# Half a one-hot product per unit, and large dense sets in six pieces, in a DLRM tower kernel

## Chip, cores and metric

The kernel runs on one core of one Trainium2 chip. The metric is the device time of one execution in microseconds (us). The profile is one execution, taken by the hardware profiler; its times are us unless marked ns. Engines: PE is TensorE's matmuls, PEld its weight loads, DVE is VectorE, ACT is ScalarE, POOL is GpSimd, SP is SyncE, which here only issues DMAs. "L409" is line 409 of the kernel file.

## The reference

For each of 512 samples, 32 embedding rows of 256 numbers are looked up, one from each of 32 tables (1000, 1250 or 12500 rows). All pairs of the 32 rows are multiplied (496 dot products), 16 dense numbers are appended, and three layers follow.

```python
e = jnp.stack([tbl_0[ids[:, 0]], ..., tbl_31[ids[:, 31]]], axis=1)      # 512 x 32 x 256
dots = jnp.einsum('bnd,bmd->bnm', e, e)
z = dots[:, iu, ju]                       # pairs i < j: 512 x 496
h = jnp.concatenate([z, dense_ctx], axis=1)
h = jnp.maximum(h @ W_top1 + b_top1, 0.0) # 512
h = jnp.maximum(h @ W_top2 + b_top2, 0.0) # 256
y = h @ W_top3                            # 512 x 1
```

## The kernel before

The samples are worked on in 32 units of 16. A unit's 512 rows (16 samples x 32 fields) are four parts of 128 rows. POOL gathers each part by one indirect DMA (L265) into `emb`, a ring of eight units, and waits for PE's transposes of the unit eight before (L259). Eight fields whose tables have 1000 rows are the last part of a unit. For units 16 to 31 that part isn't gathered: the rows are made by a product of the table with a one-hot matrix, for all 256 samples at once, table by table, while units 0 to 15 run. So units 0 to 15 have four gathers and later ones three; one part of unit 30 comes row by row through 128 small DMAs of SP (L246).

For a unit PE transposes each part in two halves of 128 columns (L501, `embT_ps`); ACT and DVE each copy one half to `embT` (L208); PE then computes the unit's dot products ("gram", L518, 64 instructions of 32 columns), one unit behind the transposes. After four units DVE and ACT copy the dots from `gram_ps` to `dots` (L201, `place_dots`, four copies of each of four strips; a group of four units is a "spread").

A table's product ("pick", L522 to L538) has two halves of 16 matmuls, one for each 128 columns of the table. Its operands are made so: SP loads the table into one of three `raw` buffers (`load_table`, L218; the loads of table 3 and later stand between groups of 16 row loads and wait until `high` and `low` of the table three before are done). ACT rounds it to `high` (L288), DVE subtracts to get `low` (L409, one instruction of 128 x 2048), each of two buffers. DVE compares the ids with the row numbers to make eight one-hots (L418), in one buffer, so those of a table wait for the whole product before it (L416). A table's two halves are done in one unit, at the units 2, 4, 6, 8, 10, 12, 14 and 15 (`PICK_AT`): the first between the transposes of the parts 0, 1 and those of the parts 2, 3, the second after them. Each half has a PSUM bank of its own (`mlp_ps`), evicted by DVE and by ACT (L214).

The dense layers run in six sets: three large ones of eight units (128 samples), and sets of 4, 2 and 2 units. A large set runs as a whole in units 9, 17 and 25: layer 1 (L557, 64 instructions) in the middle of the unit's transposes, layers 2 (L599) and 3 (L607) after them; DVE and ACT clip two column blocks each (L310, L441). The three small sets are done by strips: dots as the weights (L571), the result copied to `part_sb`, then turned round by a product with stacked identities (L586), then layers 2 and 3. They use the same two banks of `mlp_ps`, but the last set, which uses those of `embT_ps`. After unit 31's gram nothing is left but these sets.

The order on each engine is written out by hand; each engine runs its list in order, and semaphores join them. The lists are the loops over `u` at L332 (ACT), L454 (DVE) and L613 (PE). SP's list begins with the ids, table 0, the ids of single rows, the dense inputs, the ids for the one-hots, the tables 1 and 2, eight loads of first-layer weights (L235) and one of the second layer's (L236), then table 3 and the row loads.

Of the kernel before, what the change touches and what calls it, by code (L numbers as in the profile page):

```python
# [2 lines left out]
FIELDS = 32  # L3
# [29 lines left out]
PICK_AT = {u: f for f, u in enumerate((2, 4, 6, 8, 10, 12, 14, 15))}  # L33
PICKS_UNTIL = (4, 8, 8, 8, 8, 8)
RAW = 3
# [4 lines left out]
STRIPPED = (3, 4, 5)  # L40

PLACE_AT = [[k for k, (first, n) in enumerate(SPREADS) if first + n - 1 == u] for u in range(UNITS)]
PLACE_REST_AT = [[k for k, (first, n) in enumerate(SPREADS) if first + n - (0 if n == 4 else 1) == u]
                 for u in range(UNITS)]
# [18 lines left out]
def build_program(nc, tables, ids, single_ids, picked_ids, slot_rows, picked_tables, dense_t, w1_in, b1_in, w2_in, b2_in, w3_in, y_out):  # L63
# [10 lines left out]
    with ExitStack() as ctx:  # L74
# [23 lines left out]
        onehot = sbuf("onehot", [P, ROWS_EACH, PICKED_N], fp32r)  # L98
# [41 lines left out]
        pick_dve = sem("pick_dve")  # L140
# [25 lines left out]


        own = [[ps[:, :, :].rearrange("d g s -> d (g s)") for ps in embT_ps[r]] for r in range(2)]
        shared = [ps[:, :] for ps in mlp_ps]

        def banks(b, stage):
            if b < len(BATCHES) - 1:
                return shared
            return own[1] if stage == "h1" else own[0]

        def part_ps(b, h):
            return banks(b, "part")[h][:, 0:HIDDEN1 // 2]

        def h1_ps(b, m):
            n = UNIT * BATCHES[b][1]  # L180
            return banks(b, "h1")[m // 2][:, n * (m % 2):n * (m % 2 + 1)]

        def h2_ps(b, m):
            return banks(b, "h2")[m][:, 0:UNIT * BATCHES[b][1]]

        def y_ps(b, first, n):
            return banks(b, "y")[0][0:1, first:first + n]
# [22 lines left out]
        def pick_ps(c):  # L210
            return shared[c][:, 0:PICKED_N]

        def evict_pick(copy, f, c, *args):
            return copy(pickedT[:, c, :, f], pick_ps(c), *args)  # L214
# [56 lines left out]
        def _(act):  # L271
# [19 lines left out]
            def take_pick(f):  # L291
                act.wait_ge(pick_done, CHUNKS * f + 2)
                evict_pick(act.activation, f, 1, ACT.Copy).then_inc(pick_act, 1)

            def place_dots(k, t):
                first, n = SPREADS[k]
                act.wait_ge(gram_done, first + n)
                for q in range(STRIPS):
                    last = spread(act.activation, k, t, q, ACT.Copy)
                if t == 1:  # L300
                    last.then_inc(dots_act, 1)

            def take_part(b):
                act.wait_ge(part_done, 2 * (b - STRIPPED[0]) + 1)
                act.activation(part_sb[:, 0:HIDDEN1 // 2], part_ps(b, 0), ACT.Copy).then_inc(part_act, 1)

            def clip_h1(b):
                act.wait_ge(h1_done, 2 * b + 1)
                for m in (0, 1):
                    last = act.activation(h1T[:, m, 0:UNIT * BATCHES[b][1]], h1_ps(b, m), ACT.Relu,  # L310
                                          bias=b1[:, m:m + 1])
                last.then_inc(h1_act, 1)

            def clip_h2(b):
                n = UNIT * BATCHES[b][1]
                act.wait_ge(h2_done, 2 * b + 1)
                act.activation(h2T[:, 0, 0:n], h2_ps(b, 0), ACT.Relu, bias=b2[:, 0:1]).then_inc(h2_act, 1)
# [14 lines left out]
            for u in range(UNITS):  # L332
                if u == 29:
                    take_part(3)
                take_embT(u)
                if u in PICK_AT:
                    take_pick(PICK_AT[u])
                if u == 30:
                    clip_h2(3)
                    take_y(3)  # L340
                for k in PLACE_AT[u]:
                    place_dots(k, 0)
                if u in PICK_AT and PICK_AT[u] + 1 < len(PICKED):
                    split_table(PICK_AT[u] + 1)
                if u in (9, 17, 25):
                    clip_h2(u // 8 - 1)
                    take_y(u // 8 - 1)
                for k in PLACE_REST_AT[u]:
                    place_dots(k, 1)
                if u in (8, 16, 24):  # L350
                    clip_h1(u // 8 - 1)
                if u == 29:
                    clip_h1(3)
                if u == 30:
                    take_part(4)
            clip_h1(4)
            clip_h2(4)
# [7 lines left out]
        def _(dve):  # L365
# [26 lines left out]
            def take_embT(u):  # L392
                if u >= HELD:
                    dve.wait_ge(gram_done, u - HELD + 1)
                if u >= PICKED_UNIT:
                    dve.wait_ge(pick_dve, len(PICKED))
                    dve.wait_ge(pick_act, len(PICKED))
# [6 lines left out]
            def split_table(f):  # L404

                if f >= SPLIT:
                    dve.wait_ge(pick_done, CHUNKS * (f - SPLIT + 1))
                dve.wait_ge(high_done, f + 1)
                dve.tensor_tensor(low[:, f % SPLIT, :, :], raw[:, f % RAW, :, :],  # L409
                                  high[:, f % SPLIT, :, :].bitcast(fp32), ALU.subtract).then_inc(low_done, 1)  # L410

            def one_hots(f):

                dve.wait_ge(picked_here if f == 0 else picked_rest_here, 16)
                if f >= 1:
                    dve.wait_ge(pick_done, CHUNKS * f)  # L416
                for s in range(ROWS_EACH):
                    dve.tensor_scalar(onehot[:, s, :], picked_sb[:, f, :],  # L418
# [3 lines left out]
            def take_pick(f):  # L422
                dve.wait_ge(pick_done, CHUNKS * f + 1)
                evict_pick(dve.tensor_copy, f, 0).then_inc(pick_dve, 1)

            def place_dots(k, t):
                first, n = SPREADS[k]
                dve.wait_ge(gram_done, first + n)
                for q in range(STRIPS):
                    last = spread(dve.tensor_copy, k, t, q)  # L430
# [285 lines left out]
```

## Time and profile before

| | us |
|---|---|
| median of three runs (228.03 to 230.18) | 229.95 |
| the profiled execution, as timed | 231.78 |
| its span in the trace | 230.0 |
| mean granted clock of TensorE, as a share of 2.4 GHz | 0.846 |

The span is the time from the first to the last recorded instruction of the profiled execution; the rows further down count from its start. A granted clock of 1.00 is 2.4 GHz, of 0.50 is 1.2 GHz; a value between them is a mean over a stretch that has both. Idle time of an engine is put down to what ended last of the things that it waited for ("issue" where the profile shows nothing).

### The profile page before, as it was taken

How to read it: one execution, taken by the hardware profiler on the slowest of the kernel's cores; microseconds unless marked ns; L12 is line 12 of the kernel's file. 1: busy time of each engine (PE TensorE's matmuls, PEld its weight loads, DVE VectorE, ACT ScalarE, POOL GpSimd, SP SyncE). 2: the span in 40 equal slices, each digit the busy share in tenths (PEclk: the TensorE clock that was granted, in tenths of full speed). 3: DMA queues.
4: the chain of work that ended last, by engine and by line, in shares of the span. 5: the costliest groups of instructions: out<-in, count | busy, mean ns of one | idle time of the engine just before them, and what ended most of it. 6: DMA issues, size and time to landing. Idle time of an engine off the chain costs nothing.

```text
span 230.0 us, 7074 instructions
## 1 busy us (share of the span) xinstructions
PE 165.3 (72%) x2960; PEld 143.1 (62%) x2960; DVE 95.1 (41%) x242; ACT 64.7 (28%) x160; POOL 116.6 (51%) x116
## 2 busy tenths in 40 slices
PE   0253974939748598939677678994959985958696
PEld 0231954929648596929576668974839964655465
DVE  1561165491655306472836352235360225143401
ACT  0231151341514212341605051124150224134412
POOL 4787777777777778776744063167772000000000
PEclk9999996785958799997959797998597998875877
DMA  4799995737347333732312022033332000000000
GB/s 69 269 351 396 379 395 172 263 97 270 111 129 254 98 114 102 260 106 71 93 51 69 4 71 72 0 83 106 113 101 68 0 3 3 3 0 3 4 0 0
DMA packets 9124, 27.34 MB, mean 119 GB/s; under 512 B 2819, under 2 KB 3204, under 8 KB 8069
## 3 DMA queue, kind: packets, MB, share of 16 engines
q0 software_dynamic: 5328, 14.56, 20.4%
q1 hardware_dynamic: 3332, 12.33, 15.0%
q8 instruction: 23, 0.38, 0.7%
q14 instruction: 9, 0.07, 0.1%
q10 hardware_dynamic: 432, 0.00, 0.1%
HBM read 26.88 MB, written 0.00 MB: 117 GB/s over the span
## 4 chain that ended last, share of the span: by engine, by line
PE 55%; DVE 24%; POOL 8%; issue 7%; DMA 4%; ACT 2%; DVEq 0%; ACTq 0%
PE mlp_ps L535 17%; PE mlp_ps L557 12%; POOL emb L265 8%; PE gram_ps L518 7%; DVE low L409 7%; PE embT_ps L501 7%; DVE onehot L418 6%; DVE dots L201 6%; PE mlp_ps L599 4%; DVE embT L208 3%; PE mlp_ps L571 3%; DMA emb<-in_tables,rows 3%; PE embT_ps L571 2%; ACT dots L201 1%; DMA ids_sb<-in_ids 1%
## 5 line engine op out<-in xcount | busy, mean ns | idle before, releaser
L265 POOL DMA_INDIRECT emb<-in_tables,rows x111 | 116.1, 1046 | 56.6 <-issue 31.1
L535 PE MATMUL mlp_ps<-onehot,high 128*128 128x256 f32 x128 | 42.7, 356 | 17.4 <-DVE low L409 17.4
L501 PE MATMUL embT_ps<-ident,emb 128*128 128x128 f32 x222 | 40.8, 317 | 15.4 <-DMA emb<-in_tables,rows 15.4
L535 PEld LDWEIGHTS mlp_ps<-onehot,high 128*128 128x128 f32 x128 | 32.1, 251 | 18.2 <-DVE low L409 18.1
L208 DVE COPY embT<-embT_ps 128x512 f32<-128x512 f32 (+1 forms) x32 | 19.9, 622 | 56.9 <-PE embT_ps L501 56.8
L518 PE MATMUL gram_ps<-embT 128*32 128x32 f32 x2048 | 29.8, 209 | 19.0 <-DVE embT L208 15.3
L208 ACT ACTIVATE embT<-embT_ps 128x512 f32<-128x512 f32 (+1 forms) x32 | 17.4, 542 | 86.7 <-PE embT_ps L501 86.6
L518 PEld LDWEIGHTS gram_ps<-embT 128*32 128x32 f32 x2048 | 24.8, 120 | 27.1 <-DVE embT L208 19.4
L501 PEld LDWEIGHTS embT_ps<-ident,emb 128*128 128x128 f32 x222 | 28.7, 160 | 20.0 <-issue 15.2
L535 PE MATMUL mlp_ps<-onehot,low 128*128 128x256 f32 x128 | 40.3, 337 | 0.0
L535 PEld LDWEIGHTS mlp_ps<-onehot,low 128*128 128x128 f32 x128 | 32.2, 252 | 0.0
L557 PE MATMUL mlp_ps<-dots,w 128*128 128x128 f32 x192 | 26.7, 310 | 3.8 <-DVE dots L201 3.8
L557 PEld LDWEIGHTS mlp_ps<-dots,w 128*128 128x128 f32 x192 | 26.2, 225 | 4.3 <-issue 3.2
L201 DVE COPY dots<-gram_ps 32x112 f32<-32x112 f32 (+5 forms) x80 | 20.9, 261 | 17.9 <-PE gram_ps L518 16.9
L201 ACT ACTIVATE dots<-gram_ps 32x112 f32<-32x112 f32 (+5 forms) x80 | 19.4, 242 | 17.4 <-PE gram_ps L518 16.4
L418 DVE TENSOR_SCALAR onehot<-picked_sb,slot_row 128x256 fp32r<-128x256 int32 x64 | 20.1, 384 | 5.7 <-PE mlp_ps L535 5.7
L409 DVE TENSOR_TENSOR low<-raw,high 128x2048 fp32r<-128x2048 f32 x8 | 18.3, 2288 | 0.6 <-ACT high L288 0.6
L288 ACT ACTIVATE high<-raw 128x2048 fp32r<-128x2048 f32 x8 | 15.4, 1929 | 0.0
L599 PE MATMUL mlp_ps<-h1T,w 128*128 128x128 f32 (+2 forms) x80 | 12.1, 309 | 4.6 <-ACT h1T L310 4.5
L599 PEld LDWEIGHTS mlp_ps<-h1T,w 128*128 128x128 f32 x80 | 11.2, 219 | 5.2 <-ACT h1T L310 4.8
L441 DVE TENSOR_SCALAR h1T<-mlp_ps,b 128x128 f32<-128x128 f32 (+2 forms) x10 | 2.7, 313 | 27.5 <-PE mlp_ps L557 27.4
L214 ACT ACTIVATE pickedT<-mlp_ps 128x256 f32<-128x256 f32 x8 | 5.2, 645 | 11.4 <-PE mlp_ps L535 11.4
(43 smaller groups left out, 58.6 us busy)
## 6 DMA issues: line engine op xcount, KB each, us to landing
raw<-in_tables SPq DMA_DIRECT2D x8, 1024.0 KB, 6.7
w<-in_w SPq DMA_DIRECT2D x8, 256.0 KB
emb_single<-in_tables SPq DMA_DIRECT2D x128, 1.0 KB
emb<-in_tables,rows POOLq DMA_INDIRECT x111, 3.8
picked_sb<-in_picked_ids SPq DMA_DIRECT2D x1, 896.0 KB, 4.8
w<-in_w SPq DMA_DIRECT2D x1, 512.0 KB, 14.9
picked_sb<-in_picked_ids SPq DMA_DIRECT2D x1, 128.0 KB, 5.6
ids_sb<-in_ids SPq DMA_DIRECT2D x1, 68.0 KB, 2.0
```

The costliest lines, as they stand in the source:

```text
L201: return copy(dst, src.rearrange("i g j -> i j g"), *args)
L208: return copy(dst, src, *args)
L265: pool.indirect_dma_start(emb[:, u % RING, g, :], None, tables, bass.IndirectOffsetOnAxis(rows[:, g, u:u + 1], 0),).then_inc(emb_here[u % ...
L288: act.activation(high[:, f % SPLIT, :, :], raw[:, f % RAW, :, :], ACT.Copy).then_inc(high_done, 1)
L409: dve.tensor_tensor(low[:, f % SPLIT, :, :], raw[:, f % RAW, :, :], high[:, f % SPLIT, :, :].bitcast(fp32), ALU.subtract).then_inc(low_don ...
L418: dve.tensor_scalar(onehot[:, s, :], picked_sb[:, f, :], float(PICKED_ROWS - 1), slot_row[:, s:s + 1], ALU.min, ALU.is_equal).then_inc(one ...
L501: last = pe.transpose(embT_ps[u % 2][c][:, g, :], src[:, P * c:P * (c + 1)], ident[:, :])
L518: last = pe.matmul(gram_ps[k % 2][FIELDS * t:FIELDS * (t + 1), slot, :], e, e, start=(c == 0), stop=(c == CHUNKS - 1))
L535: last = pe.matmul(pick_ps(c), part[:, f % SPLIT, s, P * c:P * (c + 1)], onehot[:, s, :], start=(s == 0 and n == 0), stop=(s == ROWS_EACH ...
L557: last = pe.matmul(h1_ps(b, m), w1[:, j, P * m:P * (m + 1)], dots[:, j, columns(b)], start=(j == 0), stop=(j == JO - 1))
L571: last = pe.matmul(part_ps(b, h)[n * t:n * (t + 1), :], dots[:, j + t, columns(b)], w1[:, j + t, half * h:half * (h + 1)], start=(j == 0), ...
L599: last = pe.matmul(h2_ps(b, m), w2[:, c, P * m:P * (m + 1)], h1T[:, c, 0:n], start=(c == 0), stop=(c == M1 - 1))
```

## The change

Half a product runs in each of the units 0 to 15, after the gram. The one-hots get a second buffer, and `raw` has two buffers instead of three. `low` is made by four instructions of 128 x 512. Both halves use one bank (`mlp_ps[1]`), and ACT evicts both. The large dense sets use the other bank (`mlp_ps[0]`), and each is cut into six pieces, one per unit: four of layer 1 (16 instructions each), layer 2, layer 3. Set 0 runs in units 10 to 15, set 1 in 18 to 23, set 2 in 26 to 30 (layers 2 and 3 both in unit 30). ACT clips all of their blocks. The dots of a spread are placed by ACT and DVE in two halves, in the two units that follow it. PE does all transposes of a unit at a stretch. Set 3's strips are 512 columns wide instead of twice 256, sets 4 and 5 use the banks of `embT_ps`, and the order of the last unit is another. The core of the diff:

```diff
-PICK_AT = {u: f for f, u in enumerate((2, 4, 6, 8, 10, 12, 14, 15))}
-RAW = 3
+RAW = 2
+DENSE_SETS = 3
+PLACE = {}
+for n_ in range(6):
+    PLACE.setdefault(4 * n_ + 4, []).append((n_, 0))
+    PLACE.setdefault(4 * n_ + 5, []).append((n_, 1))
+PLACE[28] = [(6, 0), (6, 1)]
+PLACE[30] = [(7, 0), (7, 1)]
+PIECES = {8 * b_ + 10 + n_: (b_, n_) for b_ in range(DENSE_SETS) for n_ in range(6)}
...
-        onehot = sbuf("onehot", [P, ROWS_EACH, PICKED_N], fp32r)
+        onehot = sbuf("onehot", [P, SPLIT, ROWS_EACH, PICKED_N], fp32r)
...
+        def banks(b):
+            if b < DENSE_SETS:
+                return [mlp_ps[0], mlp_ps[0]]
+            return [mlp_ps[1], mlp_ps[1]] if b == DENSE_SETS else own[b - DENSE_SETS - 1]
...
-        def pick_ps(c):
-            return shared[c][:, 0:PICKED_N]
+        def pick_ps():
+            return mlp_ps[1][:, 0:PICKED_N]
...
@@ ACT
+            def take_pick(f, c):
+                act.wait_ge(pick_done, CHUNKS * f + c + 1)
+                evict_pick(act.activation, f, c, ACT.Copy).then_inc(pick_act, 1)
...
@@ ACT, the list
             split_table(0)
-            for u in range(UNITS):
...
+            for u in range(UNITS - 1):
+                take_embT(u)
+                for k, half in PLACE.get(u, ()):
+                    place_dots(k, half)
+                if u < PICKED_UNIT:
+                    f, c = divmod(u, CHUNKS)
+                    if c == 0 and f + 1 < len(PICKED):
+                        split_table(f + 1)
+                    take_pick(f, c)
+                if u in PIECES and u < UNITS - 2:
+                    b, n = PIECES[u]
+                    if n < M1:
+                        clip_piece(b, n)
+                    elif n == M1:
+                        clip_h2(b)
+                    else:
+                        take_y(b)
                 if u == 29:
                     take_part(3)
...
+            clip_h2(2)
+            clip_h1(3)
+            take_y(2)
+            place_dots(8, 0)
+            place_dots(8, 1)
+            clip_h2(3)
+            take_y(3)
+            take_part(4)
+            take_embT(UNITS - 1)
             clip_h1(4)
+            place_dots(9, 0)
+            place_dots(9, 1)
             clip_h2(4)
...
@@ DVE, split_table
-                dve.tensor_tensor(low[:, f % SPLIT, :, :], raw[:, f % RAW, :, :],
-                                  high[:, f % SPLIT, :, :].bitcast(fp32), ALU.subtract).then_inc(low_done, 1)
+                for s in range(0, ROWS_EACH, 2):
+                    last = dve.tensor_tensor(low[:, f % SPLIT, s:s + 2, :], raw[:, f % RAW, s:s + 2, :],
+                                             high[:, f % SPLIT, s:s + 2, :].bitcast(fp32), ALU.subtract)
+                last.then_inc(low_done, 1)
...
@@ DVE, one_hots
-                if f >= 1:
-                    dve.wait_ge(pick_done, CHUNKS * f)
+                if f >= SPLIT:
+                    dve.wait_ge(pick_done, CHUNKS * (f - SPLIT + 1))
...
@@ DVE, the list
+            for u in range(UNITS - 1):
+                take_embT(u)
+                for k, half in PLACE.get(u, ()):
+                    place_dots(k, half)
+                if u < PICKED_UNIT - 2:
+                    f, c = divmod(u, CHUNKS)
+                    (one_hots, split_table)[c](f + 1)
+            place_dots(8, 0)
+            place_dots(8, 1)
+            take_part(4)
+            take_embT(UNITS - 1)
             clip_h1(4)
+            place_dots(9, 0)
+            place_dots(9, 1)
             clip_h2(4)
...
@@ PE, pick
-                if f >= 1:
-                    pe.wait_ge((pick_dve, pick_act)[c], f)
+                if CHUNKS * f + c >= 1:
+                    pe.wait_ge(pick_act, CHUNKS * f + c)
...
+            def layer1_piece(b, m):
+                if m == 0:
+                    dots_here(b)
+                    if b >= 1:
+                        pe.wait_ge(y_ready, b)
+                else:
+                    pe.wait_ge(h1_act, M1 * b + m)
+                for j in range(JO):
+                    last = pe.matmul(h1_ps(b, m), w1[:, j, P * m:P * (m + 1)], dots[:, j, columns(b)],
+                                     start=(j == 0), stop=(j == JO - 1))
+                last.then_inc(h1_done, 1)
...
@@ PE, layer1_strips
+                if b == DENSE_SETS:
+                    pe.wait_ge(pick_act, CHUNKS * len(PICKED))
+                    for j in range(0, JO, strips):
+                        for t in range(strips):
+                            last = pe.matmul(mlp_ps[1][n * t:n * (t + 1), :], dots[:, j + t, columns(b)],
+                                             w1[:, j + t, :], start=(j == 0), stop=(j == JO - strips))
+                    last.then_inc(part_done, 1)
+                    return
...
@@ PE, the list
+            for u in range(UNITS - 1):
+                transposes(u, range(gathered_parts(u)))
+                if u >= 1:
+                    gram(u - 1)
+                if u < PICKED_UNIT:
+                    pick(*divmod(u, CHUNKS))
...
+                if u in PIECES:
+                    b, n = PIECES[u]
+                    if n < M1:
+                        layer1_piece(b, n)
+                    elif n == M1:
+                        layer2(b)
+                    else:
+                        layer3(b)
                 if u == 29:
                     layer1_strips(3)
                 if u == 30:
                     gather_strips(3)
+                    layer3(2)
             u = UNITS - 1
             transposes(u, (0,))
             gram(u - 1)
+            layer2(3)
             transposes(u, (1,))
+            layer3(3)
             layer1_strips(4)
             transposes(u, (2,))
             gather_strips(4)
```

## Rows read from the trace of the kernel before

**Rows 1.** The page: busy time of each engine, its share of the span, and instructions.

```profile
PE 165.3 (72%) x2960; PEld 143.1 (62%) x2960; DVE 95.1 (41%) x242; ACT 64.7 (28%) x160; POOL 116.6 (51%) x116
```

**Rows 2.** The list of waits: engine, line, releaser, total us, times, longest us.

```profile
POOL emb L265 <- PE embT_ps L501: 23.7, 8, 8.6
...
PEld mlp_ps L535 <- DVE low L409: 18.1, 6, 3.9
```

**Rows 3.** The chain that ended last in order of time: start us, us, what.

```profile
49.38 2.21 DVE low L409
51.63 3.78 PE mlp_ps L535 x16
...
58.62 1.99 DVE onehot L418 x7
...
64.14 2.30 DVE low L409
...
94.21 1.93 PE mlp_ps L535 x16
```

**Rows 4.** Timeline of POOL: start us, us, engine, line, operation, idle before it.

```profile
4.78 0.95 POOL L265 DMA_INDIRECT emb<-in_tables,rows  x1 [0.30 <-issue]
...
13.54 2.75 POOL L265 DMA_INDIRECT emb<-in_tables,rows  x1 [0.30 <-issue]
...
114.87 2.87 POOL L265 DMA_INDIRECT emb<-in_tables,rows  x1 [0.30 <-issue]
```

**Rows 5.** Timeline of DVE, the operations at line 409.

```profile
13.16 2.29 DVE L409 TENSOR_TENSOR low<-raw,high 128x2048 fp32r<-128x2048 f32 x1 [0.55 <-ACT high L288]
...
114.64 2.28 DVE L409 TENSOR_TENSOR low<-raw,high 128x2048 fp32r<-128x2048 f32 x1
```

**Rows 6.** The page's costliest groups: busy us, mean ns, idle before and its releaser.

```profile
L265 POOL DMA_INDIRECT emb<-in_tables,rows x111 | 116.1, 1046 | 56.6 <-issue 31.1
...
L288 ACT ACTIVATE high<-raw 128x2048 fp32r<-128x2048 f32 x8 | 15.4, 1929 | 0.0
...
L214 ACT ACTIVATE pickedT<-mlp_ps 128x256 f32<-128x256 f32 x8 | 5.2, 645 | 11.4 <-PE mlp_ps L535 11.4
```

**Rows 7.** Windows: us, busy of PE, PEld, DVE, ACT, POOL, granted clock, DMA.

```profile
86.00:100.00 14.00, 12.15 (x253) 10.57 (x250) 8.06 (x16) 4.81 (x8) 10.94 (x11) 1.00 0.49 167
...
160.00:166.00 6.00, 5.87 (x192) 4.95 (x196) 2.91 (x9) 1.46 (x4) 4.48 (x6) 0.50 0.37 108
```

**Rows 8.** Line 265, gathers issued from 148 to 180 us: landing counted from issue.

```profile
DMA to landing us min/median/max: 2.7/2.8/3.9
```

**Rows 9.** Line 222, the table load issued at 19.9 us: landing counted from issue.

```profile
DMA to landing us min/median/max: 17.1/17.1/17.1
```

**Rows 10.** Timeline of SP's queue: sixteen loads of single rows.

```profile
21.66 7.49 SPq L246 DMA_DIRECT2D emb_single<-in_tables  x16
```

**Rows 11.** Timeline of PE in short units after unit 16.

```profile
153.67 0.75 PE L518 MATMUL gram_ps<-embT 128*32 128x32 f32 x64 [0.23 <-DVE embT L208]
154.36 0.88 PE L501 MATMUL embT_ps<-ident,emb 128*128 128x128 f32 x6
...
162.44 1.44 PE L518 MATMUL gram_ps<-embT 128*32 128x32 f32 x64
163.82 1.54 PE L501 MATMUL embT_ps<-ident,emb 128*128 128x128 f32 x6
```

**Rows 12.** Windows inside the first dense set, line 557: PE, PEld busy, granted clock.

```profile
79.00:80.00 1.00, 1.00 (x7) 1.00 (x7) 0.50 0.43 131
...
83.00:84.00 1.00, 1.00 (x11) 1.00 (x11) 1.00 0.40 123
```

**Rows 13.** Timeline of the last 36 us: strips of set 3, two layers 2.

```profile
194.41 4.86 PE L571 MATMUL mlp_ps<-w,dots 128*64 128x256 f32 x32 [0.28 <-DVE dots L201]
...
204.01 3.68 PE L599 MATMUL mlp_ps<-h1T,w 128*128 128x64 f32 x16 [2.40 <-ACT h1T L310]
...
218.81 1.97 PE L599 MATMUL mlp_ps<-h1T,w 128*128 128x32 f32 x16 [2.14 <-ACT h1T L310]
```

More of the change, by code:

```diff
@@ L139, in build_program @@
         pick_done = sem("pick_done")
-        pick_dve = sem("pick_dve")
         pick_act = sem("pick_act")
@@ L298, in place_dots, with clip, clip_piece @@
                 for q in range(STRIPS):
[L299 to L300 removed]
+                    last = spread(act.activation, k, half, q, ACT.Copy)
+                if half == 1:
                     last.then_inc(dots_act, 1)
             def take_part(b):
[L304 to L305 removed]
+                if b == DENSE_SETS:
+                    act.wait_ge(part_done, 1)
+                    act.activation(part_sb[:, :], mlp_ps[1][:, :], ACT.Copy).then_inc(part_act, 1)
+                else:
+                    act.wait_ge(part_done, 2 * (b - DENSE_SETS))
+                    act.activation(part_sb[:, 0:HIDDEN1 // 2], part_ps(b, 0), ACT.Copy).then_inc(part_act, 1)
+            def clip(b, m):
+                return act.activation(h1T[:, m, 0:UNIT * BATCHES[b][1]], h1_ps(b, m), ACT.Relu,
+                                      bias=b1[:, m:m + 1])
+            def clip_piece(b, m):
+                act.wait_ge(h1_done, M1 * b + m + 1)
+                clip(b, m).then_inc(h1_act, 1)
             def clip_h1(b):
[L308 to L311, printed above, removed]
+                act.wait_ge(h1_done, M1 * DENSE_SETS + (1 if b == DENSE_SETS else 2 * (b - DENSE_SETS)))
+                for m in range(M1 if b == DENSE_SETS else 2):
+                    last = clip(b, m)
                 last.then_inc(h1_act, 1)
@@ L315, in clip_h2 @@
                 n = UNIT * BATCHES[b][1]
-                act.wait_ge(h2_done, 2 * b + 1)
-                act.activation(h2T[:, 0, 0:n], h2_ps(b, 0), ACT.Relu, bias=b2[:, 0:1]).then_inc(h2_act, 1)
+                act.wait_ge(h2_done, b + 1 if b <= DENSE_SETS else 2 * b - DENSE_SETS)
+                for m in range(M2 if b <= DENSE_SETS else 1):
+                    last = act.activation(h2T[:, m, 0:n], h2_ps(b, m), ACT.Relu, bias=b2[:, m:m + 1])
+                last.then_inc(h2_act, 1)
             def take_y(b):
@@ L611, in _ @@
             pe.wait_ge(ident_ready, 1)
-            transposes(0, (0, 1, 2, 3))
-            for u in range(1, UNITS - 1):
-                transposes(u, (0, 1))
-                gram(u - 1)
-                if u in PICK_AT:
-                    pick(PICK_AT[u], 0)
-                if u == 9:
+            for u in range(UNITS - 1):
[4 more added lines that the diff above has]
+                    pick(*divmod(u, CHUNKS))
+                if u == 10:
                     pe.wait_ge(dense_here, 16)
```

163 lines of the change are left out of this document (43 added, 120 removed).

## The prediction

> **What bounds the kernel now.** I read the share of each engine first, then the list of waits, then the chain that ended last in order of time, and the timelines of POOL and DVE. The first shows that no engine is full: PE is busy for 165.3 of 230.0 us, DVE for 95.1, ACT for 64.7, POOL for 116.6 [rows 1]. So waits decide, and they come in two sorts. PE's weight loads of the one-hot product wait 18.1 us in six waits for DVE's `low`, and POOL's gathers wait 23.7 us in eight waits for PE's transposes, because the ring of eight units is full [rows 2]. The chain shows the loop that makes both: `low` (2.2 us), then the first half product (3.78), then the second, then the eight one-hots of the next table, which must wait until the product has let go of the only one-hot buffer, then dots, then `low` again: from 49.38 to 64.14, 14.76 us for one table [rows 3]. Two units go through in that time, while POOL needs 4 x 1.25 = 5.0 us to issue the gathers of a unit [rows 4], 10.0 for two. From unit 8 on POOL therefore runs into its ring, and PE gets its work late. What the gathers lose there stands behind the last of them as serial work of PE.
>
> One thing more stands in the timeline of POOL. A gather takes 0.95 us, but seven take 2 to 2.9; the first (13.54, 2.75 us) and the last (114.87, 2.87) stand here [rows 4]. Each began while DVE ran `low`, and ended some 0.8 us after it: 13.16 + 2.29 = 15.45 against 16.29, and 114.64 + 2.28 = 116.92 against 117.74 [rows 5]. Over all gathers that is 116.1 - 111 x 0.95 = 10.7 us [rows 6].
>
> **Part by part.** *The product.* 256 products, 64 one-hot instructions and 16 evictions of a half product stay as they were; they are only put elsewhere. With two one-hot buffers, DVE makes table f+1's one-hots in unit 2f and its `low` in unit 2f+1, while PE does table f. DVE and ACT have room: the stretch 86 to 100 us holds one table's whole work and more, with 8.06 us of DVE and 4.81 of ACT [rows 7], against 10.0 us of gathers for two units. The 18.1 us of waiting for `low` go, and what is late next is the gather.
>
> *The added wait.* Both halves now share one bank, so each half product waits for ACT's eviction of the one before (0.65 us [rows 6]). Behind it on PE are the dense piece and the next unit's transposes. Between two halves PE has eight transposes and a gram, about 1.9 us, so I take 0; if ACT is late by the whole of a `high` (1.93 us [rows 6]) just then, it costs up to 0.7 us a unit, 16 x 0.7 = 11 us, which the slack below mostly takes.
>
> *`low` in four pieces.* DVE's time for it is not on the path any more. For the gathers it matters: a gather that finds DVE in a piece waits for at most a quarter of `low`, some 0.6 us, on average 0.3, and in 2.4 us about 1.6 gathers ask, so 0.5 us a table, 8 x 0.5 = 4 us in place of 10.7. The bounds are 0 and 10.7. The rows say that the gather waits for the instruction that runs, so I take 4. The Trainium skill, page "SBUF — State Buffer", section "Who interferes with whom", says that a `tensor_tensor` shares only the read interface with GpSimd and infers that descriptor generation needs the write one; by that a gather would not wait for `low` at all, the seven long gathers would have another cause, and the pieces would change nothing (the second rival). The trace disagrees in all seven cases with its ends 0.8 us after `low`.
>
> *When the gathers end.* The second starts at 4.78 [rows 4]. Units 0 to 29 have 64 + 42 = 106, so the last of unit 29 starts at 4.78 + 104 x 1.25 + 4 = 138.8, if the ring never blocks, and lands 2.8 us later, the median late in the run [rows 8]: 141.6.
>
> *Does PE keep up?* The start is worse than now. With two raw buffers instead of three, table 2 goes to SP's queue behind nine weight loads, where table 3 stood; that one needed 17.1 us from 19.9 on [rows 9], so table 2 lands at 37. ACT then needs 1.93 for `high`, DVE 2.29 for `low` (41.3), and ACT's eviction of table 1's first half, queued behind that `high`, comes at 39.6. PE's unit 3 ends at 39.6 + 3.78 = 43.4 and unit 4 at 47.3. Later tables are asked for in time: SP issues sixteen row loads (7.5 us [rows 10]) between two of them, and a buffer has 20 us.
>
> From then on, at the full clock: a unit has a gram (0.75) and six transposes (0.88) [rows 11], with eight 1.17; a half product is 1.93 [rows 3]; a dense piece is 16 instructions at 11 a us, 1.45 us (at half clock 7 a us, 2.29) [rows 12]. Units 5 to 9: 5 x 3.85 = 19.3, so 66.6. Units 10 to 15: 6 x 5.30 = 31.8, so 98.4. Units 16 to 25: 10 x 1.63, four pieces, one layer 2 (1.97) and one layer 3 (four instructions at 11 a us, 0.4), 24.5, so 122.9. The last gather of unit 26 lands at 4.78 + 95 x 1.25 + 4 + 2.8 = 130.3. PE has some 7 us in hand there and POOL sets the pace: the start costs nothing at the end. If that cover goes, each us that PE is slower beyond 7 is paid in full.
>
> *The dense sets.* Their 192 + 48 instructions stay. They leave three solid stretches of 9 us and go into units where PE would wait for a gather (3.08 us of work against 3.75 of gathers). All their clips go to ACT, one or two a unit, beside idle time. Dots are placed in two halves a unit apart, with the same number of copies. Cost 0; bounds 0 to 3 us, if a piece waits for dots of the unit before.
>
> *The end.* From 141.6: two transposes, gram, last piece 0.3 + 0.75 + 1.45 = 144.1; the strips of set 3 as they were, 4.86 [rows 13], though in 16 wide instructions instead of 32: 149.0 (16 x 512 columns alone are 3.4 us at 2.4 GHz and 6.8 at 1.2). From there to the end it is 230.0 - 199.3 = 30.7 now. Layer 2 and 3 of the third large set come in (1.97 + 0.4). They fill the wait of 2.40 ahead of set 3's layer 2, and the reordered last unit takes set 4's clips ahead of the dots, which removes the wait of 2.14 [rows 13]: 30.7 + 2.4 - 2.4 - 2.1 = 28.6. Sum 177.6. To it I add 3 us for the clock: one drop to 1.2 GHz as that of 160 to 166 (granted 0.50) [rows 7] close to the end, when no slack is left to make it good. That is 180.6 of span. The profiled execution was 231.78 for 230.0 of span, and the median of the runs 229.95, so span and median run are equal to a tenth: 180.6.
>
> **The rivals.** *PE at half clock.* A PE that waits a little in every unit may lose its clock. For it: 160 to 166 was at 0.50 in just such a stretch of short units; against it, 86 to 100 was at 1.00 with PE busy 12.15 of 14 us [rows 7]. At half clock a gram is 1.44 and six transposes 1.54 [rows 11], so units cost 2.05 + 1.44 + 3.78 = 7.3, with a piece 9.6, after unit 16 3.0 and 5.3. If half of the units fall, u26 starts at 122.9 + 30 = 153, and the end is 153 + 16.7 + 4.9 + 28.6 = 203. If all do: 47.3 + 36.4 + 57.4 + 41.7 + 21.1 + 4.9 + 28.6 = 237, slower than before. A PE that never waits would end at 122.9 + 12.3 + 4.9 + 28.6 = 168.7 at full clock, and 68.7 later at half, so it passes 230 when nine tenths of its units are at 1.2 GHz. The Trainium skill's page "TensorE: Matmul & The Clock Gate", section "A second HAM failure mode: psum-queue depth-cycling", tells of such a kernel, which went to and fro between the levels because PE idled briefly between groups; it speaks for this rival. Against it a PE at half clock has no gaps left (7.3 us of work against 5.0 of gathers), and the trace shows that a full PE gets its clock back, inside a dense set from 7 to 11 instructions a us [rows 12].
>
> *Gathers wait as before.* If DVE's four pieces follow each other so closely that POOL does not get in, 10.7 us stay instead of 4: 187.3.
>
> *The product doesn't come earlier.* If `low` stays the last to arrive, six tables at 14.76 from 41.3 give 129.9, then 24.5, 12.3, 4.9 and 28.6: 200. DVE's 8.06 us a table speak against it.
>
> **How the numbers follow.** The forecast, 174 to 187 by its own bounds, gets 0.62; gathers as before (187) 0.14; half of the clock (203) 0.10; the product late (200) 0.03; all at half clock (237) 0.04; the rest, mainly below 172, 0.07. So the time is 180.6, and the range 172 to 200, which leaves out the slowest cases and the fast rest. Faster by over 1%, about what a measurement of this kernel can tell from no change, is 0.94, within it 0.02, slower 0.04.
>
> **What would show it.** The waits of PE for `low` gone from the list after the first units; POOL never waiting for PE's transposes; the last gather's start near 145; no gather above 1.6 us; PE waiting for gathers in units 18 to 29; the strips of set 3 starting near 144 to 147; the start held up by table 2 near 37. Wrong would be: long gathers beside the four pieces, a granted clock near 0.5 through most units, or POOL in wait for its ring.

## The result and the profile after

The changed kernel takes 171.31 us (median of four, 170.27 to 173.88) against 230.06 (228.03 to 230.75) in the same stretch of runs: a ratio of 0.744, 95% interval 0.737 to 0.751. The profiled execution took 171.06 us with a span of 169.3. The forecast was 180.6, its range 172 to 200: the direction was right, and the gain of 58.8 us was larger than forecast, by enough to fall just outside the range.

The page of the changed kernel, the busy shares (compare [rows 1]) and the chain by engine:

```profile
PE 141.1 (83%) x2944; PEld 125.3 (74%) x2944; DVE 89.6 (53%) x245; ACT 73.6 (43%) x180; POOL 107.0 (63%) x116
...
POOL 55%; PE 23%; issue 18%; DMA 3%; DVE 0%; ACT 0%; ACTq 0%
```

PE does the same work in 24 us less busy time (16 instructions fewer, as set 3's strips are wider), and the chain that ended last is now POOL's: "issue" is the 0.30 us between two gathers. The list of waits of the changed kernel (engine, line, releaser, total, times, longest), against [rows 2]:

```profile
PE embT_ps L510 <- DMA emb<-in_tables,rows: 13.4, 5, 10.9
...
PEld mlp_ps L541 <- ACT pickedT L220: 7.1, 3, 5.4
...
PEld mlp_ps L541 <- DVE low L434: 5.6, 3, 4.0
...
POOL emb L271 <- PE embT_ps L510: 0.3, 1, 0.3
```

POOL's 23.7 us of waiting for PE fell to 0.3; the waits for `low` fell from 18.1 to 5.6 us, of which 4.0 are the first unit's, and the longest wait for ACT's copy is that of unit 3. PE now waits for gathers: 10.9 of the 13.4 us are the first one, and the other 2.5 stand in units 25 and 26. The timeline of POOL, against [rows 4]:

```profile
23.80 1.42 POOL L271 DMA_INDIRECT emb<-in_tables,rows  x1 [0.30 <-issue]
...
49.41 1.41 POOL L271 DMA_INDIRECT emb<-in_tables,rows  x1 [0.30 <-issue]
...
136.37 0.95 POOL L271 DMA_INDIRECT emb<-in_tables,rows  x1 [0.30 <-issue]
...
142.62 0.95 POOL L271 DMA_INDIRECT emb<-in_tables,rows  x1 [0.30 <-issue]
```

These are the two longest gathers, the last of unit 29, and the last of all. All gathers together lose 106.5 - 111 x 0.95 = 1.1 us [rows 6]. The timeline of PE, first the start, then from unit 26 to the last unit, against [rows 11] and [rows 13]:

```profile
36.82 0.58 PE L541 MATMUL mlp_ps<-onehot,high 128*128 128x256 f32 x1 [5.30 <-ACT pickedT L220]
...
40.40 1.52 PE L510 MATMUL embT_ps<-ident,emb 128*128 128x128 f32 x8
...
127.92 0.69 PE L510 MATMUL embT_ps<-ident,emb 128*128 128x128 f32 x2 [0.63 <-DMA emb<-in_tables,rows]
...
129.55 3.78 PE L563 MATMUL mlp_ps<-dots,w 128*128 128x128 f32 x16
...
134.78 2.05 PE L563 MATMUL mlp_ps<-dots,w 128*128 128x128 f32 x16
...
143.65 3.65 PE L576 MATMUL mlp_ps<-w,dots 128*64 128x512 f32 x16
...
153.15 2.00 PE L613 MATMUL mlp_ps<-h1T,w 128*128 128x64 f32 x16
...
155.98 1.93 PE L584 MATMUL embT_ps<-w,dots 128*32 128x256 f32 x32
...
159.81 1.97 PE L613 MATMUL embT_ps<-h1T,w 128*128 128x32 f32 x16
161.71 1.93 PE L584 MATMUL embT_ps<-w,dots 128*32 128x256 f32 x32
```

The timeline of ACT at the start:

```profile
34.33 1.91 ACT L294 ACTIVATE high<-raw 128x2048 fp32r<-128x2048 f32 x1 [7.00 <-DMA raw<-in_tables]
```

In unit 3 the half product waits 5.30 us for ACT's copy, which stands behind `high` of table 2, and that waited 7.00 us for the table. So unit 4 begins at 40.40. Until 127.92 PE waits for the last gather of unit 26. The piece behind it took 3.78 us at half clock, the next one 2.05. The strips of set 3 begin at 143.65. Behind them nothing is slow any more: set 3's layer 2 took 2.00 us where it took 3.68, and the strips of sets 4 and 5 1.93 each, where the same instructions took this long before:

```profile
211.66 3.01 PE L571 MATMUL mlp_ps<-w,dots 128*32 128x256 f32 x32
...
220.71 3.60 PE L571 MATMUL embT_ps<-w,dots 128*32 128x256 f32 x32
```

The last stretch in windows (us, busy time of PE, PEld, DVE, ACT, POOL, granted clock, DMA), from the start of set 3's strips to the end, first the kernel before, then the changed one:

```profile
194.40:199.30 4.90, 4.89 (x33) 2.85 (x34) 0.00 (x0) 0.38 (x1) 0.00 (x0) 0.75 0.00 0
199.30:212.00 12.70, 9.51 (x172) 7.75 (x176) 5.06 (x21) 4.37 (x19) 0.00 (x0) 0.67 0.01 3
212.00:221.00 9.00, 6.82 (x126) 4.95 (x122) 3.96 (x18) 3.82 (x17) 0.00 (x0) 0.88 0.01 3
221.00:230.00 9.00, 6.91 (x64) 4.57 (x56) 1.16 (x5) 1.56 (x7) 0.00 (x0) 0.69 0.00 0
```

```profile
143.60:147.30 3.70, 3.70 (x19) 1.13 (x18) 0.00 (x0) 0.37 (x1) 0.00 (x0) 1.00 0.13 35
147.30:156.00 8.70, 8.32 (x191) 7.32 (x191) 3.85 (x17) 6.50 (x28) 0.00 (x0) 1.00 0.02 5
156.00:162.00 6.00, 5.98 (x133) 4.93 (x134) 3.20 (x14) 3.21 (x14) 0.00 (x0) 1.00 0.01 3
162.00:169.30 7.30, 5.19 (x64) 4.05 (x56) 1.16 (x5) 1.56 (x7) 0.00 (x0) 0.89 0.00 0
```

Before, PE is busy for 28.1 of 35.6 us at granted clocks of 0.67 to 0.88; after, for 23.2 of 25.7 us at 1.00 (0.89 in the last window, whose end is idle). The idle time fell by 5.0 us, the busy time by 4.9, although layers 2 and 3 of the third large set (2.05 + 0.60 us) came in. Three stretches of the kernel before, in windows of the same form, were at half clock throughout:

```profile
194.40:196.10 1.70, 1.69 (x8) 1.00 (x10) 0.00 (x0) 0.00 (x0) 0.00 (x0) 0.50 0.00 0
204.00:213.50 9.50, 8.70 (x110) 6.45 (x114) 2.50 (x12) 2.39 (x11) 0.00 (x0) 0.50 0.01 2
221.00:224.00 3.00, 3.00 (x32) 1.32 (x25) 0.07 (x1) 0.38 (x1) 0.00 (x0) 0.50 0.00 0
```

PE was busy for 13.4 us in them.

### The profile page after: what moved, and what is told of

It reads as the page before. It is cut to its first block, busy times and chain, and to the rows that moved or that the text cites. A ratio compares the mean times of both kernels' runs of the same rounds, so it can differ in the third digit from the quotient of the medians.

```text
span 169.3 us, 7059 instructions
## 1 busy us (share of the span) xinstructions
PE 141.1 (83%) x2944; PEld 125.3 (74%) x2944; DVE 89.6 (53%) x245; ACT 73.6 (43%) x180; POOL 107.0 (63%) x116
## 4 chain that ended last, share of the span: by engine, by line
POOL 55%; PE 23%; issue 18%; DMA 3%; DVE 0%; ACT 0%; ACTq 0%
POOL emb L271 55%; PE mlp_ps L563 6%; PE gram_ps L527 3%; PE embT_ps L510 3%; PE mlp_ps L613 2%; PE embT_ps L613 2%; PE embT_ps L584 2%; PE mlp_ps L576 2%; DMA emb<-in_tables,rows 2%; DMA ids_sb<-in_ids 1%; PE embT_ps L599 1%; PE mlp_ps L625 1%; PE mlp_ps L599 0%; ACT h2T L335 0%; DVE rows L395 0%
## 5 line engine op out<-in xcount | busy, mean ns | idle before, releaser
L271 POOL DMA_INDIRECT emb<-in_tables,rows x111 | 106.5, 960 | 35.5 <-issue 33.2
L541 PE MATMUL mlp_ps<-onehot,high 128*128 128x256 f32 x128 | 35.8, 313 | 11.8 <-ACT pickedT L220 6.6
L510 PE MATMUL embT_ps<-ident,emb 128*128 128x128 f32 x222 | 33.6, 290 | 13.4 <-DMA emb<-in_tables,rows 13.4
L214 DVE COPY embT<-embT_ps 128x512 f32<-128x512 f32 (+1 forms) x32 | 20.0, 624 | 44.8 <-PE embT_ps L510 44.6
L541 PEld LDWEIGHTS mlp_ps<-onehot,high 128*128 128x128 f32 x128 | 26.5, 207 | 13.1 <-ACT pickedT L220 7.1
L541 PE MATMUL mlp_ps<-onehot,low 128*128 128x256 f32 x128 | 34.0, 299 | 0.0
L541 PEld LDWEIGHTS mlp_ps<-onehot,low 128*128 128x128 f32 x128 | 26.6, 208 | 0.0
L434 DVE TENSOR_TENSOR low<-raw,high 128x512 fp32r<-128x512 f32 x32 | 20.1, 690 | 7.3 <-ACT high L294 7.2
L444 DVE TENSOR_SCALAR onehot<-picked_sb,slot_row 128x256 fp32r<-128x256 int32 x64 | 19.9, 380 | 0.9 <-DMA picked_sb<-in_picked_ids 0.8
L220 ACT ACTIVATE pickedT<-mlp_ps 128x256 f32<-128x256 f32 x16 | 10.2, 638 | 20.0 <-PE mlp_ps L541 20.0
L318 ACT ACTIVATE h1T<-mlp_ps,b 128x128 f32<-128x128 f32 (+1 forms) x16 | 5.3, 352 | 18.5 <-PE mlp_ps L563 18.3
L613 PE MATMUL mlp_ps<-h1T,w 128*128 128x128 f32 (+1 forms) x64 | 8.0, 279 | 0.0
## 6 DMA issues: line engine op xcount, KB each, us to landing
w<-in_w SPq DMA_DIRECT2D x1, 512.0 KB, 13.5
```

The source lines that it names most:

```text
L214: return copy(dst, src, *args)
L220: return copy(pickedT[:, c, :, f], pick_ps(), *args)
L271: pool.indirect_dma_start(emb[:, u % RING, g, :], None, tables, bass.IndirectOffsetOnAxis(rows[:, g, u:u + 1], 0),).then_inc(emb_here[u % ...
L434: last = dve.tensor_tensor(low[:, f % SPLIT, s:s + 2, :], raw[:, f % RAW, s:s + 2, :], high[:, f % SPLIT, s:s + 2, :].bitcast(fp32), ALU.s ...
L444: dve.tensor_scalar(onehot[:, f % SPLIT, s, :], picked_sb[:, f, :], float(PICKED_ROWS - 1), slot_row[:, s:s + 1], ALU.min, ALU.is_equal).t ...
L510: last = pe.transpose(embT_ps[u % 2][c][:, g, :], src[:, P * c:P * (c + 1)], ident[:, :])
```

## The experiments

Each is timed beside the kernel before on one chip; where the runs gave a ratio to it, the interval stands with it. For comparison: the changed kernel has 171.31 us and 0.744 (0.737 to 0.751).

**`low` in one instruction again.**

```diff
-                for s in range(0, ROWS_EACH, 2):
-                    last = dve.tensor_tensor(low[:, f % SPLIT, s:s + 2, :], ...)
-                last.then_inc(low_done, 1)
+                dve.tensor_tensor(low[:, f % SPLIT, :, :], ...).then_inc(low_done, 1)
```

> The changed kernel, with `low` made by one DVE instruction of 128 x 2048 again instead of four. Theory A (a gather waits for the DVE instruction that runs): the long gathers of 2 to 2.9 us come back, seven or eight of them, some 10 us in all against 1.9 now; the gather of unit 26 lands some 8 us later than 127.9, PE waits for it, and the time is 178 to 181 (171.3 now). Theory B (the long gathers have another cause, and the pieces change nothing): no gather over 1.5 us, 171 to 172.

Measured: 181.29 us (179.78 to 183.31), ratio 0.791 (0.781 to 0.801). Its timeline of POOL, and behind it that of DVE:

```profile
13.65 2.81 POOL L271 DMA_INDIRECT emb<-in_tables,rows  x1 [0.30 <-issue]
...
21.86 3.02 POOL L271 DMA_INDIRECT emb<-in_tables,rows  x1 [0.31 <-issue]
...
91.91 2.26 POOL L271 DMA_INDIRECT emb<-in_tables,rows  x1 [0.30 <-issue]
```

```profile
91.06 2.29 DVE L433 TENSOR_TENSOR low<-raw,high 128x2048 fp32r<-128x2048 f32 x1
```

Eight gathers took 1.9 to 3.0 us again. The last of them ended at 91.91 + 2.26 = 94.17, 0.82 us behind the end of `low` at 93.35. PE's waits for gathers rose from 13.4 to 25.4 us. Theory A holds, with a time a little above its 178 to 181: the four pieces are worth 10 us here.

**The same four pieces in the kernel before**, and nothing else changed.

> The kernel before, with `low` in four DVE instructions of 128 x 512 and nothing else. In either theory of the gathers their seven long ones shrink to under 1.5 us. Theory A (in the kernel before POOL waits for its ring anyway, so its gain there turns into longer waits for PE's transposes): 228 to 233 (230.1 before), the wait of POOL for PE up from 23.7 by some 5 to 9 us. Theory B (the gathers were a bound of their own): 220 to 225.

Measured: 232.35 us (230.35 to 232.63), beside 231.53 for the kernel before (224.67 to 232.75). The list of waits of this run:

```profile
POOL emb L265 <- PE embT_ps L503: 33.8, 9, 8.3
```

No gather took over 1.3 us, and the 9.2 us that all gathers together saved (116.1 to 106.9) turned into 10.1 us more of waiting for PE [rows 2]. The same edit is worth nothing where POOL waits for its ring, and 10 us where POOL sets the pace.

**`high` and `low` ahead, in the kernel before.** ACT and DVE make the next table's operands at the start of a product's unit instead of behind the product.

```diff
 # ACT and DVE alike, ahead of the unit's copy
+                if u in PICK_AT and PICK_AT[u] + 1 < len(PICKED):
+                    split_table(PICK_AT[u] + 1)
                 take_embT(u)
...
 # ACT, behind its copy of the product; DVE's two calls of split_table behind it go likewise
-                if u in PICK_AT and PICK_AT[u] + 1 < len(PICKED):
-                    split_table(PICK_AT[u] + 1)
```

> The kernel before, with one thing moved: `high` (ACT) and `low` (DVE) of the next table are made at the start of a product's unit, while PE works on that product, instead of behind it; one one-hot buffer, whole products, whole dense sets and `low` in one instruction as they were. Theory A (the loop came from the order: `low` stood behind the product, the one-hots and the dots on DVE): a table's loop falls from 14.8 us to 10 or 11, eight times, so 200 to 210, with the wait of PE for `low` near 0. Theory B (the single one-hot buffer alone keeps the loop, or PE's other waits take its place): 222 to 230.

Measured: 210.86 us (206.61 to 211.74), beside 230.73 for the kernel before (227.20 to 232.56). The chain in order of time of this run (start, us, what):

```profile
49.38 3.35 PE mlp_ps L533 x16
...
53.16 1.92 PE mlp_ps L533 x16
55.18 1.88 DVE onehot L418 x7
...
57.72 0.60 DVE embT L208
...
59.13 2.10 PE mlp_ps L533 x16
```

From product to product it is 59.13 - 49.38 = 9.75 us, in place of 14.76 [rows 3], and PE has no wait for `low` left, nor POOL one for PE. Theory A holds, with a time a little above its 200 to 210. Some 20 us of the gain are thus only a matter of the order on ACT and DVE; the two buffers of `low` that this needs were there already.

**One one-hot buffer in the changed kernel**, filled behind `low` in the odd units.

```diff
-        onehot = sbuf("onehot", [P, SPLIT, ROWS_EACH, PICKED_N], fp32r)
+        onehot = sbuf("onehot", [P, ROWS_EACH, PICKED_N], fp32r)
...
-                    (one_hots, split_table)[c](f + 1)
+                    if c == 1:
+                        split_table(f + 1)
+                        one_hots(f + 1)
```

> The changed kernel, with one buffer of one-hots instead of two, made by DVE after `low` in the odd units, when the table's product before has ended. Theory A (what freed PE is that `low` and the one-hots are made a unit ahead and a product is cut in two; the one-hots follow closely enough that PE waits 0.3 to 0.6 us a table): 171 to 174. Theory B (the second buffer is what opened the loop): the loop of the one-hots comes back with 2.4 us for each of seven tables, less some 2 us of PE's slack: 183 to 188.

Measured: 170.77 us (170.37 to 171.60). The second buffer brings nothing that these runs show; PE's weight loads wait 0.2 us in all for one-hots. A likely reason, not tested: behind a half product PE still has transposes and a gram, and each one-hot is asked for one at a time.

**Both halves of a product in the odd units.**

```diff
 # PE; ACT copies both halves in the odd units
-                if u < PICKED_UNIT:
-                    pick(*divmod(u, CHUNKS))
+                if u < PICKED_UNIT and u % CHUNKS == 1:
+                    pick(u // CHUNKS, 0)
+                    pick(u // CHUNKS, 1)
...
```

> The changed kernel, with both halves of a table's product in the odd units 1 to 15 instead of one half in each unit; the operands are made as early as now. In the shared bank the second half waits for ACT's copy of the first, some 0.9 us a table, and 7.2 us in all, less 2 to 3 us of waits for gathers in units 24 to 26 that hide some of it. Theory A (the operands ready a unit ahead are what freed PE; halves spread over all units only hide those waits): 174 to 178. Theory B (the spread itself is needed, as PE waits for the table or the gathers in between): 183 or more.

Measured: 173.66 us (170.79 to 176.76), ratio 0.757 (0.748 to 0.766). The runs scatter too far to tell it from the changed kernel, and its lower end is below theory A. In the run of 170.79, the profiled one, PE's waits for ACT's copy were 10.0 us in eight waits, against 6.6 in the changed kernel. The spread over all units is not needed for the gain; theory B falls.

**Whole large sets.** The six pieces of a set one after the other in the units 10, 18 and 26.

```diff
 # PE; ACT's clips likewise
-                if u in PIECES:
...
+                if u in (10, 18, 26):
+                    b = u // 8 - 1
+                    for m in range(M1):
+                        layer1_piece(b, m)
+                    layer2(b)
+                    layer3(b)
```

> The changed kernel, with each large dense set whole in one unit (10, 18 and 26), its six pieces one after the other, and the half products as they are. It tells how much of the gain is the half products and how much the pieces. Each block then waits for the clip of the one before in the shared bank, 0.5 to 0.8 us for five steps, some 3 us a set. Theory A (the half products bring nearly all; the pieces only hide these waits and a little PE idle time): 173 to 179. Theory B (the pieces are needed, as a set in one stretch makes PE late for the gathers): 185 or more, with POOL in wait for its ring again.

Measured: 184.78 us (183.86 to 187.18), beside 231.53. Neither theory had it: the time is that of theory B, but POOL does not wait for its ring (its last gather starts at 142.65). PE's timeline shows the price:

```profile
72.51 2.05 PE L559 MATMUL mlp_ps<-dots,w 128*128 128x128 f32 x16 [0.46 <-ACT h1T L318]
...
82.80 0.60 PE L621 MATMUL mlp_ps<-h2T,w 128*1 128x128 f32 x4 [0.71 <-ACT h2T L335]
```

Each step behind another waits 0.46 us, and layer 3 waits 0.71: the blocks share a bank that the kernel lets PE write only after ACT's copy, and layers 2 and 3 need the clipped results. From 70.10 to 83.33 the set takes 13.2 us; the same steps as pieces are four times 1.8, 1.8 and 0.5, 9.5 us. So 3.7 us a set are lost, 11 us in three. Nearly all of the 13.5 us more stand between the start of set 0 and set 3's strips: 87.4 us (70.10 to 157.51), against 74.0 in the changed kernel (69.63 to 143.65). There PE waits 7.6 us behind steps of the sets, and 3.5 us ahead of grams, mostly in units left without a piece, against 0.4 in the changed kernel. To tell the waits from the stretch itself, the next run keeps layer 1's stretch and drops the waits.

**Layer 1 of a set at a stretch, without waits in it.** ACT clips all four blocks behind the last, layers 2 and 3 follow in the next two units.

```diff
 # PE; ACT's clips likewise
+                b, n = u // 8 - 1, u % 8 - 2
+                if 0 <= b < DENSE_SETS and n == 0:
+                    for m in range(M1):
+                        layer1_piece(b, m)
+                if 0 <= b < DENSE_SETS and n == 1:
+                    layer2(b)
+                if 0 <= b < DENSE_SETS and n == 2:
+                    layer3(b)
```

> The changed kernel, with the four pieces of layer 1 of a large set at a stretch in one unit (10, 18, 26) and without a wait between them (ACT clips all four blocks behind the last), layer 2 in the next unit and layer 3 in the one after. The whole sets cost 184.8 against 171.3; this tells why. Theory A (the loss was the waits between the steps of a set, 3.7 us a set and the cover that they take away): no wait in the set, 170 to 173. Theory B (a set in one stretch is itself the loss, as PE is late for gathers and for the copies behind them): 180 or more.

Measured: 173.27 us (171.86 to 174.79), ratio 0.761 (0.755 to 0.766). That is 2 us over the changed kernel, a little more than theory A allowed, and far from theory B. The stretch itself, in PE's timeline:

```profile
69.49 7.31 PE L560 MATMUL mlp_ps<-dots,w 128*128 128x128 f32 x64
```

7.31 us at full clock, where [rows 12] come from a set that took 9.0. So what the pieces save over whole sets in one bank is mostly the waits between the steps (of layers 2 and 3 too, which this run puts into units of their own); spreading layer 1 is worth some 2 us.

**Table 2 ahead of the weights.**

```diff
-            for f in range(1, RAW):
+            for f in range(1, RAW + 1):
                 load_table(f)
```

> The changed kernel, with table 2 loaded ahead of the layer weights instead of behind them. The wait of PE from 31.5 to 40.4 us should go, in either theory. Theory A (the start is covered, as POOL's gathers set the pace at unit 26): the gather of unit 26 still lands near 128 and the time moves by less than 1.5 us, 170 to 172. Theory B (PE is the bound from start to end): about 8 us less, 162 to 165.

Measured: 170.98 us (169.91 to 171.73), ratio 0.750 (0.743 to 0.757). No change: the slow start is covered, as the forecast had it. PE's waits for gathers rose from 13.4 to 17.5 us instead.

**The third set one unit earlier, with table 2 ahead**, and **layer 1 at a stretch, with table 2 ahead.** Both try to use PE's spare time before unit 26 for work that stands behind the last gathers.

> The changed kernel, with table 2 loaded ahead of the weights, and the third large set one unit earlier (units 25 to 30), so that its layers 2 and 3 don't stand behind the last gathers. Theory A (POOL sets the pace to unit 29, and PE's work behind its last gather is paid in full): about 2 us less than now, 168.5 to 170. Theory B (PE is the bound): as much as the early table alone brings, and the shift brings nothing.

> As the run with layer 1 at a stretch, and table 2 loaded ahead of the weights. Layers 2 and 3 of the third set then stand in units 27 and 28 instead of 30, and PE has the 8 us of the start in hand. Theory A (the start is covered, POOL sets the pace to unit 29, only the work behind its last gather counts): 167 to 170, less by the 2.5 us of those two layers where PE has time for them earlier. Theory B (PE is short of time in units 18 to 29, so that work only changes its place): 170 to 172.

Measured: 171.81 (169.59 to 172.00) and 173.25 us (169.55 to 174.92). In both, one run of five or six is near 169.6, as theory A has it, and the others are not (171.64 to 172.00 and 170.62 to 174.92, in part above both theories); the profile is of that one run, so why the others are slower stays open. Neither is a better kernel than the changed one.

**Dots ahead of the clips in the last unit**, as the kernel before had it.

```diff
-            clip_h1(4)
             place_dots(9, 0)
             place_dots(9, 1)
+            clip_h1(4)
```

> The changed kernel, with the last unit's dots placed ahead of the clips of set 4 on ACT and DVE, as in the kernel before. One wait of PE of about 2 us comes back ahead of set 4's layer 2 (2.14 before). Theory A (a wait costs its own length, and the clock falls after it as well): the strips of set 5, 1.8 us at full clock now, take 3 us or more, and the time is 174.5 to 176.5. Theory B (only the wait itself): 173 to 174, with the clock at 1.00 behind it.

Measured: 175.68 us (174.65 to 177.52), ratio 0.768 (0.760 to 0.776). The timeline of PE in the run of 177.52, the slowest of the four:

```profile
163.08 3.62 PE L613 MATMUL embT_ps<-h1T,w 128*128 128x32 f32 x16 [2.15 <-ACT h1T L318]
166.63 3.15 PE L584 MATMUL embT_ps<-w,dots 128*32 128x256 f32 x32
```

One wait of 2.15 us, and behind it layer 2 takes 3.62 us for 1.97 and the strips 3.15 for 1.93, at a granted clock of 0.50 until 169: 2.9 us more than the wait. The three other runs (174.65, 174.81 and 176.56) are 3.3 to 5.3 us above the changed kernel; if their wait is as long, which no profile shows, the clock costs an estimated 1.2 to 3.1 us in them. Theory A holds, in its time and in the strips behind the wait.

**A pause ahead of set 3's strips.** Three more subtractions on DVE after unit 29's copy, whose results are not used, and PE waits for them.

```diff
+                if u == 29:
+                    for n in range(3):
+                        last = dve.tensor_tensor(low[:, n % 2, :, :], ...)
+                        last.then_inc(pause_done, 1)
+                        dve.wait_ge(pause_done, n + 1)
...
                 if u == 29:
+                    pe.wait_ge(pause_done, 3)
                     layer1_strips(3)
```

> The changed kernel, with three more subtractions of 128 x 2048 on DVE after unit 29's copy (their results are not used), for which PE waits ahead of the strips of set 3: a wait of 4.5 to 5.5 us where there is none now. It measures what a wait there costs beside itself. Theory A (most of what the end was forecast too long was the clock: rows of before were taken at half clock after waits): the strips and what follows run at a granted clock near 0.5 for some us, and the time is 178 to 181. Theory B (the clock had little part in it, the waits themselves were what went): 175.5 to 177.

Measured: 177.68 us (177.54 to 180.15), between the two. The timeline of PE:

```profile
148.77 5.02 PE L583 MATMUL mlp_ps<-w,dots 128*64 128x512 f32 x16 [5.23 <-DVE low L481]
```

The wait is 5.23 us, and the strips behind it take 5.02 for 3.65, at a granted clock of 0.50 for the first 2.8 of these. Then the clock is back, and behind it PE has no wait over 0.4 us: 5.23 + 1.37 = 6.6 us against 6.4 measured. A drop of the clock costs 1.4 us here and 2.9 in the profiled run above. The last gather, issued at 142.73 while DVE ran these subtractions, took 2.15 us.

## Why the prediction missed

**The loop and its waits: right.** The waits for `low` went but for those of the first units, POOL no longer waits for PE, and what comes last is the gather. The run on the kernel before shows the cause apart: operands made ahead, 14.76 to 9.75 us a table. That the second one-hot buffer has a part in it, as the prediction put it, the runs do not show.

**The gathers: right in kind, too dear in size.** A gather waits for the DVE instruction that runs, and the four pieces let POOL in between: shown by the one instruction put back. I took 4 us for what is left; it is 1.1. The last gather of unit 29 started at 136.37 (138.8 forecast). The rival by which the gathers wait as before falls, and that gathers wait for `low` at all is shown by the same run. The Trainium skill, page "SBUF — State Buffer", section "Who interferes with whom", infers that a `tensor_tensor` leaves free the write interface that descriptor generation needs, though it has that instruction contend with GpSimd's reads of SBUF. The 23 long gathers of three kernels do not agree with the inference, by which they would not wait; which of the two interfaces a gather waits for, no run here shows.

**The start: right in kind, late in size.** Table 2 held PE up in unit 3 until 36.8 (39.6 forecast), and unit 4 ended at 44.8 (47.3 forecast). Loading that table early moved nothing, so these 2.5 us had cover, as the forecast had it.

**PE's pace: right in sum, with a misread price.** I took a dense piece as 1.45 us from the counts in [rows 12]. A window counts an instruction that reaches over its edge in both windows, so 11 a us was too many; a piece takes 1.8 to 2.0 us. Units 10 to 15 took 32.9 us (31.8 forecast). Unit 16 began at 98.0 (98.4 forecast), because unit 4 had ended at 44.8 instead of 47.3. From there to unit 26 the pieces cost more than forecast and the gathers came sooner, so the 7 us that PE was to have in hand were some 2.5, and PE waited for gathers in units 25 and 26 alone, not in units 18 to 29 as the prediction had it.

**Up to set 3's strips** the sum was right to half a us, by luck: they began at 143.65 (144.1 forecast), but the last gather of unit 29 came 2.4 us sooner than forecast, and from its landing (139.1) to the strips PE took 4.5 us in place of 2.5. PE was 0.8 us late there, the sum had two transposes of that unit behind the gather in place of six, and the piece cost more.

**The end: the step that failed.** From there I had 4.86 + 28.6 + 3 = 36.5 us, and it took 25.7. The windows give the parts. The waits that go were 5.0 us (4.5 forecast), the layers that come in 2.65 (2.4). But PE's other work there fell from 28.1 to 23.2 - 2.65 = 20.5 us: 7.6 us that I had at 0. I carried over durations that the kernel before had at a granted clock of 0.67 to 0.88, though the same sum took away two of the waits behind which that clock had fallen (2.40 and 2.14 us). Then I added 3 us for one more drop. It came, at 126.7, but ahead of unit 29, where PE made up for nearly all of it: unit 29's transposes began at 140.0, 0.8 us behind its last gather. 7.6 + 3 is nearly all of the 11.3 us by which the span was forecast too long. The two runs that put a wait back show both the fall of the clock behind it and its price; that most of the 7.6 us are clock follows from the windows: the 13.4 us of work at half clock would be 6.7 us shorter at full clock, an estimate. No run showed them one by one.

**The rivals.** Half clock through most units did not come: a PE that is short of time has no waits, and from 70 to 120 us the granted clock was 1.00. The granted clock fell in two places before the last instructions of PE, from 34.6 to 41.4 us (units 3 and 4) and from 126.7 to 133.5 us (unit 26), both behind waits of PE (5.3 us; 1.5 us and shorter ones). The first half product, at 16.43, also took 3.6 us, though the granted clock of its rows is 1.00. The going to and fro between the levels of which the Trainium skill, page "TensorE: Matmul & The Clock Gate", section "A second HAM failure mode: psum-queue depth-cycling", tells was thus confined to these two places. That the product doesn't come earlier fell with the list of waits.

## What to carry to other kernels

When a change takes waits of TensorE away, its other instructions there get cheaper too: take their durations from rows at the clock that they will have, and don't take a drop of the clock on top where nothing is left to wait for. Operands made one step ahead, in the order of the engines' lists, can be worth more than another buffer, and a saving on an engine counts only from the point where that engine sets the pace. Count instructions from a timeline, not from windows that cut them.

## What the runs showed of the hardware

A gather issued by GpSimd waited for a VectorE subtraction with two SBUF inputs: where that took 2.29 us in one instruction, the gather ended 0.81 to 0.84 us behind it, 23 times in three kernels (seven in the kernel before, eight each in the runs with `low` in one again and with the operands ahead). In the runs that have only four instructions of 0.69 us in its place, which follow each other without a gap, no gather took over 1.5 us. A wait of TensorE of 2.15 us was followed by some 6 us of work at half clock; the wait of 5.23 us was followed by some 3.
